# Second attention: TensorE issues each slot's event before the turned head instead of after it

**Trace summary.** How to read it: one execution, slowest core, us unless ns; L and a number is a source line. 1 busy time by engine, 2 the same in 40 slices (tenths; PEclk the granted TensorE clock), 3 DMA queues, 4 the chain that set the end, 5 groups by cost and what they waited for, 6 DMA issues and landing times.

```text
span 841.9 us, 13566 instructions
## 1 busy us (share of the span) xinstructions
PE 763.4 (91%) x4169; PEld 568.9 (68%) x4169; DVE 600.5 (71%) x1444; ACT 538.0 (64%) x1656; POOL 456.1 (54%) x556
## 2 busy tenths in 40 slices
PE   8898999898997988999996888887988998999997
PEld 7776675676674766777775656565656676768785
DVE  2566758758665775868766868787757995888785
ACT  1357655646643564555557876867658886778885
POOL 0335544454443674666677876765547532556464
PEclk9779999999999999999996999999899999899999
DMA  9500000300000215333250000000000003122220
GB/s 221 187 1 1 1 2 1 102 1 1 3 1 2 77 49 169 118 107 121 93 210 1 1 1 2 1 2 1 1 0 2 1 1 109 45 64 75 62 75 27
DMA packets 18785, 40.80 MB, mean 48 GB/s; under 512 B 2656, under 2 KB 9056, under 8 KB 18336
## 3 DMA queue, kind: packets, MB, share of 16 engines
q1 hardware_dynamic: 16688, 36.81, 13.3%
q10 hardware_dynamic: 2032, 3.20, 1.5%
HBM read 38.76 MB, written 1.25 MB: 48 GB/s over the span
## 4 chain that ended last, share of the span: by engine, by line
PE 47%; DVE 23%; ACT 11%; POOL 8%; issue 8%; DMA 1%; POOLq 0%; SPq 0%; DVEq 0%; ACTq 0%
POOL h_lo L1435 7%; PE psum L503 5%; PE psum L505 5%; PE psum L504 5%; ACT probs L1722 5%; PE psum L1070 4%; PE psum L1107 3%; PE psum L2157 2%; PE psum L1160 2%; PE psum L2159 2%; PE psum L2158 2%; PE psum L1086 2%; DVE neg_max L1801 2%; PE psum L1078 2%; DVE h_lo L2297 2%
## 5 line engine op out<-in xcount | busy, mean ns | idle before, releaser
L1722 ACT ACTIVATE probs<-psum,neg_max 128x154 f32<-128x154 f32 x256 | 96.6, 399 | 34.3 <-DVE neg_max L1801 34.2
L1435 POOL TENSOR_TENSOR h_lo<-h,h_hi 128x512 fp32r<-128x512 f32 x68 | 87.7, 1291 | 49.7 <-ACT h_hi L1378 49.5
L680 ACT ACTIVATE probs<-psum,neg_max 128x150 f32<-128x150 f32 x256 | 94.9, 391 | 25.9 <-DVE neg_max L815 25.9
L2297 POOL TENSOR_TENSOR h_lo<-h,h_hi 128x512 fp32r<-128x512 f32 x40 | 54.0, 1350 | 57.8 <-ACT h_hi L2246 57.6
L553 POOL TENSOR_TENSOR rests<-probs,rden 128x88 f32<-128x88 f32 x64 | 21.4, 334 | 97.2 <-DVE rden L843 97.1
L2395 DVE TENSOR_TENSOR h<-psum,shares 128x512 f32<-128x512 f32 x80 | 54.0, 685 | 20.0 <-ACT psum L2236 18.8
L1596 POOL TENSOR_TENSOR probs<-probs,rden 128x512 f32<-128x512 f32 x64 | 66.7, 1042 | 0.0
L555 POOL TENSOR_TENSOR probs<-probs,rden 128x512 f32<-128x512 f32 x64 | 66.6, 1041 | 0.0
L1400 ACT ACTIVATE psum<-psum 128x512 f32<-128x512 f32 x64 | 37.2, 582 | 42.9 <-PE psum L505 42.3
L815 DVE TENSOR_REDUCE neg_max<-psum 128x2 f32<-128x300 f32 x128 | 54.5, 463 | 11.3 <-PE psum L505 9.4
L1801 DVE TENSOR_REDUCE neg_max<-psum 128x2 f32<-128x308 f32 x128 | 54.8, 470 | 10.2 <-PE psum L1948 9.8
(11 more groups left out here) (262 smaller groups left out, 2281.9 us busy)
## 6 DMA issues: line engine op xcount, KB each, us to landing
shares<-share_dram SPq DMA_DIRECT2D x32, 512.0 KB, 3.7
shares<-share_dram SPq DMA_DIRECT2D x20, 256.0 KB, 3.4
raw<-in_w SPq DMA_DIRECT2D x2, 2048.0 KB, 11.4
raw<-in_w SPq DMA_DIRECT2D x1, 3264.0 KB, 13.2
share_first<-share_dram SPq DMA_DIRECT2D x8, 256.0 KB, 3.3
x_tok<-in_x SPq DMA_DIRECT2D x4, 256.0 KB, 14.1
act<-share_dram SPq DMA_DIRECT2D x4, 256.0 KB, 3.6
out<-x_tok SPq DMA_DIRECT2D x4, 256.0 KB, 3.0
```

Source lines behind the costliest of these rows:

```text
L680: last = nc.scalar.activation(probs[g % 2][:, head, t, :], scores0[t][:, h, :], ACT.Exp, bias=neg_max[g % 2][:, head, t:t + 1], accum_out= ...
L1435: nc.gpsimd.tensor_tensor(h0_lo[e % SPLITS][:], h0[e % 2][:], h0_hi[e % SPLITS][:].bitcast(F32), ALU.subtract)\
L1722: last = nc.scalar.activation(probs1[g % 2][:, i, t, :], scores[i % 2][:, t, 0:CTX], ACT.Exp, bias=neg_max[g % 2][:, i, t:t + 1], accum_ou ...
L2297: engine.tensor_tensor(h1_lo[u % 4][:], src[u % 4][:], h1_hi[u % 4][:].bitcast(F32), ALU.subtract)\
```

**Timings so far.**

| what | before |
|---|---|
| device time, median of 3 | 848.47 us (845.2 to 854.07) |
| the profiled execution: its time / its span | 843.69 us / 841.9 us |
| TensorE busy in the span | 763.4 us (91%) |
| VectorE / ScalarE / GpSimd busy | 600.5 (71%) / 538.0 (64%) / 456.1 us (54%) |
| second attention, first to last exponential (L1722) | 448.1 to 613.9 us |
| 540 to 560 us: TensorE / VectorE / ScalarE / GpSimd busy | 16.15 / 14.80 / 13.37 / 15.57 us of 20 |
| granted TensorE clock in that stretch | 1.00 |

**Task.**

```python
def _L1_xattn_ref(x, y, Wq, bq, Wk, bk, Wv, bv, W1, b1, W2, b2):
    q = (x @ Wq + bq).reshape(B, N, NUM_HEADS, HEAD_DIM)
    k = (y @ Wk + bk).reshape(B, M, NUM_HEADS, HEAD_DIM)
    v = (y @ Wv + bv).reshape(B, M, NUM_HEADS, HEAD_DIM)
    scores = jnp.einsum('bnhd,bmhd->bhnm', q, k) * scale
    attn = jax.nn.softmax(scores, axis=-1)
    out = jnp.einsum('bhnm,bmhd->bnhd', attn, v).reshape(B, N, IMAGE_DIM)
    h = jax.nn.relu(out @ W1 + b1)
    return h @ W2 + b2

x = x + _L1_xattn_ref(_layernorm(x), ctx_768, ...)   # x: (4, 512, 128)
x = x + _L1_ffn_ref(_layernorm(x), ...)              # its gate logits are needed for all rows
```

**Change tried.** In the second attention's loop TensorE issues the events of a slot ahead of the turned head of the same slot. In slots (g, 3), two heads are turned (the fourth head and the rests of all four), and both now follow the event. No other engine's program changes, and no instruction is added or removed.

```diff
                         if i == 1 and g != 1 and not (begins and g < 2):
                             mix_rests(b, g - 2)
+                        for event in slots[g, i]:
+                            use(event, b, uses, before)
                         if not (begins and g == 0):
                             turn_head(b, g - 1, i)
                             if i == GH - 1:
                                 turn_head(b, g - 1, GH)
-                        for event in slots[g, i]:
-                            use(event, b, uses, before)
```

**Estimate beforehand.** It took handovers in fixed orders, with no engine full, to bound the second attention: 0.8 + 0.7 + 1.4 + 1.2 + 2.5 = 6.6 us per passage, three passages 20 us, two thirds counted as 13.5 us. Forecast 862 us, between 852 and 871.

**Effect.** The kernel now needs 1.3% more time.

| what | before | after |
|---|---|---|
| device time, median of 4 (before: a fourth execution, of 841.92 us, besides the three above) | 846.84 us (841.92 to 854.07) | 857.3 us (854.43 to 857.83) |
| ratio after / before | | 1.0129, 95% interval 1.0097 to 1.0162 |
| the profiled execution: its time / its span | 843.69 / 841.9 us | 857.83 / 856.0 us |
| second attention, first to last exponential (L1722) | 448.1 to 613.9: 165.8 us | 446.3 to 628.5: 182.2 us |
| from the last exponential's start to the end of the span | 228.0 us | 227.5 us |

The account below looks back on a forecast made before the run.

Parts of the forecast that it names:

- V, VR and the query slots: Second attention: turned head and copy come after the waiting event, delaying scans +0.8 and +0.7 us, queries +0.3 us four times.
- W2: Slot (1, 3): W2 starts only 0.3 us earlier and holds both turned heads, so x_tok comes 1.4 us later.
- K0, K1, XN, LT and LTT: Remaining event slots of the second attention, said to wait alike: 2.5 us per passage together, an estimate from the other terms.
- slack elsewhere: Slack elsewhere in the chain takes some back: two thirds of the 20 us ceiling counted, 13.5 us, all inside second attention.
- The other side: Events' results 0.6 to 1.2 us sooner, W2's chain 0.9 us shorter per passage: 845 us; chance 0.20 within 1%, 0.04 faster.

**Why the prediction was right, and which of its terms were not.**

The prediction was 862 us, 852 to 871; measured were 857.3 us, 10.5 us over the before of 846.84 (ratio 1.0129, interval 1.0097 to 1.0162). The main cause is the one it named. TensorE works in a fixed order and mostly waits at an event (the matmuls tied to a slot, which all share one PSUM bank); the turned (transposed) head, ready before that, used to be made in this time and now stands behind the wait, with the next scores and VectorE's copy. VectorE's waits for turned heads rose from 8.8 to 39.7 us, and the second attention grew from 165.8 to 182.2 us. That the number came so near is in part luck: the prediction's sum was too large for the order, and a second cost, of the clock, was missing from it.

The events below are V and VR (values), Q0 to Q3 (queries), K0 and K1 (keys), W1a, W1b and W2 (the MLP of the chunk before), XN (its normed rows), LT and LTT (its gate logits). A step is the time from VectorE's maxima in one slot to those in the next, and a passage the stretch from one chunk to the next; three of them carry all events.

- **The wait is what costs, and this is shown.** With V and VR put ahead of the turned head in their two slots (and W1a, W1b with them) the kernel took 0.97% longer (interval 0.61 to 1.33%). With only W1a and W1b ahead, which find their bank free, and V and VR behind, it took 0.07% longer (interval -0.2 to +0.35%), though the turned heads came later there too.
- **V, VR and the query slots:** forecast +0.8, +0.7 and four times +0.3 us. At full clock they took +0.87, +0.53 and, for Q0 to Q3, +0.25, +0.22, +0.20 and +0.05. In the first and third passages, where the clock was down from V until just before VR, these two steps grew by over 1.1 us each.
- **W2: +1.4 us forecast, +0.50 measured.** This term was mis-sized for the whole change, by leaving out that the slots before it are late already. With W2 alone ahead the way from the maxima to its result grew by 1.31 us.
- **K0, K1, XN, LT and LTT, "which wait alike", 2.5 us.** They don't. At full clock LT took 0.77 us, K0 0.33, LTT 0.20, K1 0.16, XN nothing, and a slot without an event gave 0.49 us back. In the whole change LT took 2.11 and 1.95 us in the first two passages, at the lower clock.
- **The clock was missing.** The prediction counted all terms at full clock. With the turned heads no longer in the waits, TensorE's granted clock fell to 0.50 (1.2 GHz, not 2.4) around the gate slot in each of the three passages, where before it stayed at 1.00 in the first two. Four transposes then take 1.05 us in place of 0.60. With dummy transposes in the waits before V, VR and LT the LT step went from 4.54 to 3.40 us in the second passage (2.62 before), and two passages from 98.87 to 94.61 us, against 87.42 before. The order and the clock work together here: in the kernel before, the third gate slot ran at 0.50 as well, and its LT step took the 2.63 us of full clock. The Trainium skill, page "TensorE: Matmul & The Clock Gate", section "HAM oscillation — how this bites in real kernels", describes the pattern for waits on a DMA: the engine stalls, the clock drops, and the next piece starts slow. The traces here show that pattern with VectorE and ScalarE in the place of the DMA, and with no single wait of TensorE over 1.8 us in these passages, where the page's DMA waits are of about 3 to 5 us.
- **Luck: terms too large in place of a term that was missing.** The sum for the order was 6.6 us a passage. With the waits filled, and so the clock up in every step that grew, two passages took 3.6 us each more than before, and the steps add up to the same. In the whole change they took 6.7 and 4.7 us more; 3.1 and 1.1 of that went with the clock. The prediction then took off a third of its sum, for slack elsewhere (two thirds of 20 are 13.3 us, and it wrote 13.5). That leaves 4.4 us a passage, near the 3.6 of the order alone, but what it made up for was the oversized W2 and LT group, and no run shows slack elsewhere. The clock then filled the gap.
- **Stage and kernel.** The stage grew by 16.4 us in the two profiled executions, which are 14.1 us apart, and the medians differ by only 10.5. That is in part chance: the four executions of before reach from 841.92 to 854.07 us. In later sessions the medians of before were 844.57 and 843.94 us, of 13 executions each.
- **The other side did not come.** Sooner results of events were to give 845 us. With W2 alone ahead the kernel took 0.63% longer (interval 0.36 to 0.89%).

That VectorE copies first was part of the argument, but not a fault to be mended. With VectorE's order turned round as well the way from the maxima to W2's result shrank to 1.89 us in two of three passages, but in the query slots VectorE then waited 0.90 us for ScalarE's q with a ready copy behind, and the kernel took 1.72% longer than before (interval 1.11 to 2.34%).

Left open is what the clock is worth in the whole time. With the waits filled the ratio to before was 1.0129 again (interval 1.0091 to 1.0168), so the 4.3 us saved in the two passages aren't confirmed by the whole times; and the filling lifted the clock only in part: in the third passage it was still down at the gate slot, and the LT step took 4.73 us.

**What to carry to other kernels.**

On an engine with a fixed order, put the work that is ready ahead of the work that still waits, slot by slot, and move ahead only what finds its inputs and its buffer free: moving W1a and W1b (first MLP layer) ahead was free, moving V and VR (values) ahead with them cost 0.97%. Read for each instruction how long the engine idled before it and who released it; work that filled such a gap can cost its full length, and hold up all behind it, once it is moved out (here the maxima behind V came 1.55 us after it and not 0.69). Price each slot by its own wait: of the events that were said to "wait alike" one cost 0.77 us and another nothing. Look at TensorE's granted clock on both sides of such gaps as well, since an average busy share of 90% says nothing of it.

**What the runs showed of the hardware.**

No wait of TensorE in the three passages of the changed kernel is longer than 1.8 us, and still its granted clock fell. In the second passage of the changed kernel it fell just after three waits of 0.61, 0.29 and 0.81 us between short pieces of scores; before, turned heads stood between those pieces and the waits came to 0.29, 0.36 and 0.61 us, and it held at 1.00. At the lower level a gate matmul of 512 columns took 0.63 us in place of 0.39. Transposes of the identity, which compute nothing of use, went with a clock of 1.00 between 500 and 504 us, where it was 0.57 without them. The scatter of one and the same kernel goes with the clock too: of the 26 later executions of before, the six with a mean granted clock of 0.966 or more took 840.1 to 843.3 us, the four with 0.958 or less 847.7 to 850.3 us. That these go together does not show which of them leads.
